# Attention heads with a lag counted in heads and extra work in the transposes' bank, GpSimd products behind two norms, and later marks in the linear attention

**Trace summary.** How to read it: one execution, slowest core, us unless ns; L and a number is a source line. 1 busy time by engine, 2 the same in 40 slices (tenths; PEclk the granted TensorE clock), 3 DMA queues, 4 the chain that set the end, 5 groups by cost and what they waited for, 6 DMA issues and landing times. The chain is left out here.

```text
span 2916.1 us, 41850 instructions
## 1 busy us (share of the span) xinstructions
PE 2366.7 (81%) x15724; PEld 1368.1 (47%) x15724; DVE 1523.5 (52%) x2621; ACT 1376.5 (47%) x2944; POOL 786.1 (27%) x373
## 2 busy tenths in 40 slices
PE   3887688878788878888888888888788888896587
PEld 2344334554355434554345543554345543554465
DVE  4332774356743576336653567435763447446733
ACT  0344235652365525754356533665256542563264
POOL 1000471015600255003630047001550029004500
PEclk7896898999999989999999999999999999897699
DMA  2110110112100120003100121001200022000101
GB/s 78 39 61 1 29 45 1 30 45 58 34 16 16 50 64 22 16 16 79 45 12 16 59 58 34 8 23 44 70 22 16 16 68 61 1 23 26 23 24 40
DMA packets 210690, 101.16 MB, mean 35 GB/s; under 512 B 137367, under 2 KB 189620, under 8 KB 210492
## 3 DMA queue, kind: packets, MB, share of 16 engines
q1 hardware_dynamic: 205052, 95.74, 12.0%
q10 hardware_dynamic: 5440, 2.75, 0.4%
HBM read 77.48 MB, written 20.99 MB: 34 GB/s over the span
## 5 line engine op out<-in xcount | busy, mean ns | idle before, releaser
L771 POOL TENSOR_TENSOR prod<-pv,mixv 128x1024 f32<-128x1024 f32 x218 | 632.9, 2933 | 256.8 <-DVE vals L1597 222.2
L1636 DVE TENSOR_REDUCE nmax<-bank 128x1 f32<-128x512 f32 x512 | 338.5, 686 | 512.9 <-PE bank L1073 512.7
L1280 ACT ACTIVATE prT<-bank 128x512 f32<-128x512 f32 x512 | 306.6, 599 | 492.4 <-PE bank L786 487.8
L713 POOL TENSOR_TENSOR rstd<-vareps,minus_half 128x4 f32<-128x4 f32 x48 | 49.4, 1029 | 1500.5 <-DVE vareps L1388 1500.5
L1293 ACT ACTIVATE pr<-bank,nmax 128x512 f32<-128x512 f32 x512 | 350.2, 687 | 85.0 <-DVE nmax L1636 84.7
L786 PE MATMUL bank<-ident,pr 128*128 128x128 f32 x2048 | 337.1, 289 | 45.3 <-ACT prT L1280 44.5
L786 PEld LDWEIGHTS bank<-ident,pr 128*128 128x128 f32 x2048 | 231.3, 145 | 275.4 <-issue 264.0
L1179 ACT ACTIVATE arena<-bank 128x512 f32<-128x512 f32 x256 | 152.9, 597 | 424.4 <-PE bank L902 399.0
L1485 DVE TENSOR_TENSOR arena<-bank,arena 128x512 f32<-128x512 f32 x256 | 175.3, 687 | 298.7 <-ACT arena L1179 140.2
L1110 PE MATMUL bank<-prT,vals 128*64 128x128 f32 x3584 | 253.2, 284 | 76.1 <-ACT prT L1280 76.1
L902 PE MATMUL bank<-h1T,Wg 128*128 128x512 f32 x512 | 280.6, 631 | 33.5 <-ACT arena L1179 30.6
(11 more groups left out here) (239 smaller groups left out, 3082.1 us busy)
## 6 DMA issues: line engine op xcount, KB each, us to landing
Wg<-in_L_ffn_Wg SPq DMA_DIRECT2D x64, 256.0 KB, 2.7
Wu<-in_L_ffn_Wu SPq DMA_DIRECT2D x64, 256.0 KB, 3.1
Wd<-in_L_ffn_Wd SPq DMA_DIRECT2D x64, 256.0 KB, 3.8
out_rows<-on SPq DMA_DIRECT2D x32, 512.0 KB, 2.6
onR<-out_rows SPq DMA_DIRECT2D x32, 512.0 KB, 4.1
xin<-in_L_attn_x SPq DMA_DIRECT2D x8, 256.0 KB, 5.5
mask_rows<-masko SPq DMA_DIRECT2D x8, 256.0 KB, 4.3
maskR<-mask_rows SPq DMA_DIRECT2D x8, 256.0 KB, 6.9
```

Source lines behind the costliest of these rows:

```text
L771: g.tensor_tensor(*value_piece(n), ALU.mult).then_inc(vprod_r[0], 1)
L1280: s.activation(prT[:, m % 3, :], TP[m % len(TP)][:, :], ACT.Copy).then_inc(pT_r[0], 1)
L1636: v.tensor_reduce(nmax[:, m % NPR:m % NPR + 1], S[turn % len(S)][:, :], X_AXIS, ALU.max, negate=True).then_inc(nmax_r[0], 1)
```

**Starting point.**

- median of three runs: 2916.2 us
- profiled execution, its own time: 2917.86 us
- span of its profile: 2916.1 us
- TensorE busy (products): 2366.7 us, 81%
- VectorE busy: 1523.5 us, 52%
- ScalarE busy: 1376.5 us, 47%
- GpSimd busy: 786.1 us, 27%
- mean granted TensorE clock: 0.935

**Computes.**

```python
# layer 0, attention part, for each sequence
h = layer_norm(x, norm1_g, norm1_b)
q, k = elu(q) + 1.0, elu(k) + 1.0
kv = einsum('bhnd,bhne->bhde', k, v)
z = 1.0 / (einsum('bhnd,bhd->bhn', q, k.sum(axis=2)) + EPS_ATTN)
attn_out = (einsum('bhnd,bhde->bhne', q, kv) * z) @ proj_w.T + proj_b
x = x + attn_out
x = x + gelu(layer_norm(x, norm2_g, norm2_b) @ fc1_w.T + fc1_b) @ fc2_w.T + fc2_b
# layer 0, experts
acc = sum over 8 experts of (silu(x @ wg) * (x @ wu)) @ wd
# layer 1, the attention with 16 heads
v = einsum('bthe,bted->bhtd', mix_v, proj_v)        # by top-2 gates
probs = softmax(einsum('bhid,bhjd->bhij', q * scale, k), axis=-1)
attn = einsum('bhij,bhjd->bihd', probs, v)
res = einsum('bthe,bthd,efd->bthf', mask_o, attn, Wo)  # mask_o by top-2 gates
return x + gb * res.sum(axis=2)
```

**Modification.** The lag between a head's scores, its transposes and its product with the values is counted in heads; a step with an extra does none of the lagging work. Extras go to the transposes' bank TB (F3 in the last sequence), and each use of it waits for the copy of the use before. Scores alternate over the score banks by the head's number. One semaphore for the score banks becomes several. ScalarE takes the exponential of a head ahead of the lagging copies; VectorE takes an extra's result in the extra's own step and not in the next. GpSimd waits after the power of norms 1 and 2 until VectorE has written the normed rows. `attn0` has 26 marks instead of 24, with its parts behind the first exponentials one mark later and those behind the second norm two later. One small product reads a broadcast operand instead of a scalar.

```diff
-MARKS = {"load": 1, "attn0": 24, ...
+MARKS = {"load": 1, "attn0": 26, ...
+HEAD_OF = [m if kind == "head" else N2 + k - FINISH_AT if FINISH_AT <= k < FINISH_AT + 5 else -N2 for k, (kind, m) in enumerate(HEAD_STEPS)]
+def lagging(k, lag):
+    m = HEAD_OF[k] - lag
+    return m if 0 <= m < N2 else None
+TB_USES = [use for k, step in enumerate(HEAD_STEPS)
+           for use in ([step] if step in EXTRA_AT else []) + ([("head", lagging(k, 2))] if lagging(k, 2) is not None else [])]
+        def extra_bank(b):
+            return F3 if is_last(b) else TB
...
 GpSimd, attn0
                 rstd_of(b, 1)
-                yield 14
+                g.wait_ge(ln_n[0], norm_at(b, 1) + 1)
+                yield 15
                 rstd_of(b, 2)
+                g.wait_ge(ln_n[0], norm_at(b, 2) + 1)
...
 TensorE, steps
+            def free_for(b, use):
+                n = TB_USES.index(use)
+                if use[0] == "head" and is_last(b):
+                    wait(pe, pT_r, b, use[1] - 1)
+                elif is_last(b):
+                    if EXTRA_AT[use] > 1:
+                        copied(b, EXTRAS[EXTRA_AT[use] - 2])
+                elif n:
+                    copied(b, TB_USES[n - 1])
...
-                    bank_k = S[turn % len(S)]
-                    if kind == "head":
-                        for odd in range(0 if x % 2 else 2):
-                            free(b, turn + odd)
-                    elif kind != "rest":
-                        free(b, turn)
+                    if (kind, x) in EXTRA_AT:
+                        free_for(b, (kind, x))
...
                         for odd in range(2):
-                            pe.matmul(S[(turn + odd) % len(S)][:, :], ...).then_inc(s_ps[0], 1)
+                            if x + odd >= len(S):
+                                wait(pe, pr_r, b, x + odd - len(S) + 1)
+                            pe.matmul(S[(x + odd) % len(S)][:, :], ...).then_inc(s_ps[0], 1)
...
-                    kind, m, turn = step_of(k - 2)
-                    if kind == "head":
-                        wait(pe, s_out, b, COPIED[k - 2])
-                        if m >= len(TP) or is_last(b):
-                            wait(pe, pT_r, b, m - len(TP) + 1)
+                    m = lagging(k, 2)
+                    if m is not None:
+                        wait(pe, pr_r, b, m + 1)
+                        free_for(b, ("head", m))
                         transposes(TP[m % len(TP)], ...).then_inc(p_T[0], 1)
-                    kind, m, turn = step_of(k - 3)
-                    if kind == "head" and m % 2:
+                    m = lagging(k, 3)
+                    if m is not None and m % 2:
...
 ScalarE, steps: the blocks for step_of(k - 4) and step_of(k - 2) move
 behind those for step k, and use lagging(k, 4) and lagging(k, 2)
...
 VectorE
-                v.tensor_scalar(kv[:, P:P + H0], head_of8[:, :], A0[:, P:P + 1], None, ALU.mult).then_inc(kv_r[0], 1)
+                v.tensor_tensor(kv[:, P:P + H0], head_of8[:, :], A0[:, P:P + 1].to_broadcast([P, H0]), ALU.mult).then_inc(kv_r[0], 1)
...
-                    kind, m, _ = step_of(k - 1)
+                    kind, m = step_of(k)
                     if kind == "result":
...
                     if kind == "back":
```

More of the change, by code:

```diff
@@ L51 @@
 NPT = 6
-MARKS = {"load": 1, "attn0": 24, "moe_in": 3, "experts": NE * NJ, "attn1": E1 + 6, "gates": 13,
+MARKS = {"load": 1, "attn0": 26, "moe_in": 3, "experts": NE * NJ, "attn1": E1 + 6, "gates": 13,
          "values": NQ * NT + 1}
@@ L102 @@
 STEP_AT = {step: k for k, step in enumerate(HEAD_STEPS) if step[0] != "rest"}
[L104 to L108, removed]
+EXTRAS = [step for step in HEAD_STEPS if step[0] not in ("rest", "head")]
+EXTRA_AT = {step: n + 1 for n, step in enumerate(EXTRAS)}
+HEAD_OF = [m if kind == "head" else N2 + k - FINISH_AT if FINISH_AT <= k < FINISH_AT + 5 else -N2 for k, (kind, m) in enumerate(HEAD_STEPS)]
[4 more added lines that the diff above has]
+           for use in ([step] if step in EXTRA_AT else []) + ([("head", lagging(k, 2))] if lagging(k, 2) is not None else [])]
 BUILD_AT = {STEP_AT["mixed", i] - BUILD_BEFORE: i for i in range(NT)}
@@ L115 @@
 MARKS["finish"] = (CLOSE_AT - FINISH_AT + 1) // 2
-MARKS["close"] = len(HEAD_STEPS) + 1 - CLOSE_AT
+MARKS["close"] = len(HEAD_STEPS) - CLOSE_AT
 CLOSE_BEHIND, BEGIN_BEHIND = 4, 28
@@ L157, in step_of @@
 def step_of(k):
-    return (*HEAD_STEPS[k], TURN[k]) if 0 <= k < len(HEAD_STEPS) else ("rest", 0, 0)
+    return HEAD_STEPS[k] if 0 <= k < len(HEAD_STEPS) else ("rest", 0)
 def build(nc, a, row_table, out):
@@ L429, in build @@
         keys_r = sem("keys_r", NP)
-        s_ps = sem("s_ps", NTURNS)
-        s_out = sem("s_out", NCOPIED)
+        s_ps = sem("s_ps", N2)
+        pr_r = sem("pr_r", N2)
+        extra_ps = sem("extra_ps", len(EXTRAS))
+        qs_r = sem("qs_r", 2 * NT)
+        ymT_r = sem("ymT_r", NT)
         nmax_r = sem("nmax_r", N2)
@@ L652, in heads @@
                 for i in range(NT - 1):
-                    yield mark_of(STEP_AT["back", 2 * i + 1] + 1)
+                    yield mark_of(STEP_AT["back", 2 * i + 1])
                     head_rows(b, i)
@@ L726, in attn0 @@
                 g.tensor_tensor(xg[:, :, :], x2g, xin[:, :, :], ALU.add).then_inc(xg_r[0], 1)
-                yield 24
+                yield MARKS["attn0"]
             def moe_in(b):
@@ L826, in attn0 @@
                 yield 3
-                for s in (s_out, xout_r, oa_r, pT_r):
+                for s in (pr_r, xout_r, oa_r, pT_r):
                     if sum(b) >= 3:
@@ L838, in attn0 @@
                     last.then_inc(qkv0_r[0], 1)
-                yield 7
+                yield 8
                 wait(pe, elu_r, b, 3)
@@ L845, in attn0 @@
                 last.then_inc(kv_ps[0], 1)
-                yield 9
+                yield 10
                 wait(pe, kv_r, b, 1)
@@ L852, in attn0 @@
                     last.then_inc(num_ps[0], 1)
-                yield 11
+                yield 12
                 wait(pe, att0_r, b, 1)
@@ L856, in attn0 @@
                 pe.matmul(A0[:, :], ones_row[:, :], proj_b_row[:, :, :].rearrange("o i c -> o (i c)"), start=True, stop=False, skip_group_check=True)
-                yield 12
+                yield 13
                 wait(pe, attT0_r, b, 1)
@@ L861, in attn0 @@
                 last.then_inc(proj_ps[0], 1)
-                yield 15
+                yield 17
                 ln_turn(b, 2, A1B)
-                yield 16
+                yield 18
                 pe.wait_ge(ln_evac[0], turn_at(b, 2) + 1)
@@ L874, in attn0 @@
                     if j < NJ:
-                        yield 17 + j
+                        yield 19 + j
                 last.then_inc(fc2_ps[0], 1)
-                yield 22
+                yield 24
                 wait(pe, y0_r, b, 1)
                 transposes(A0, lambda i: yS[:, i * P:(i + 1) * P]).then_inc(y0_T[0], 1)
-                yield 24
+                yield MARKS["attn0"]
             def moe_in(b):
@@ L1011, in begin @@
             def begin(b):
-                wait(pe, s_out, b, 0)
+                wait(pe, pr_r, b, 0)
                 wait(pe, xout_r, b, 0)
@@ L1033, in close, with copied @@
             def close(b):
[L1034 to L1047, removed]
+                yield from steps(b, CLOSE_AT, len(HEAD_STEPS))
+            def copied(b, use):
+                what, n = use
+                if what == "head":
+                    wait(pe, pT_r, b, n + 1)
+                elif what == "queries":
+                    wait(pe, qs_r, b, n + 1)
+                elif what == "back":
+                    wait(pe, on_r, b, n + 1)
+                elif what == "mixed":
+                    wait(pe, ymT_r, b, n + 1)
+                else:
+                    wait(pe, xout_r, b, n + 1)
+            def free_for(b, use):
[7 more added lines that the diff above has]
+                    copied(b, TB_USES[n - 1])
             def steps(b, first, end):
@@ L1069, in steps @@
                         if r == 0:
-                            wait(pe, s_out, b, COPIED[STEP_AT["queries", j]])
+                            wait(pe, qs_r, b, j + 1)
                         for odd in range(2):
                             half = slice(DS * odd, DS * odd + DS)
-                            pe.matmul(S[(turn + odd) % len(S)][:, :], qs[half, j % 3, r, :], keys[half, p, :], start=True, stop=True).then_inc(s_ps[0], 1)
+                            if x + odd >= len(S):
+                                wait(pe, pr_r, b, x + odd - len(S) + 1)
+                            pe.matmul(S[(x + odd) % len(S)][:, :], qs[half, j % 3, r, :], keys[half, p, :], start=True, stop=True).then_inc(s_ps[0], 1)
                     if kind == "back":
@@ L1076, in steps @@
                         for p in range(NJ):
-                            last = pe.transpose(bank_k[:, p * P:(p + 1) * P], oaT[:, NJ * (x % 2) + p, :], ident[:, :])
```

(70 more changed lines are left out.)

18 lines of the change are left out of this document (9 added, 9 removed).

**Estimate beforehand.** TensorE, busy 2,367 of 2,916 us, was taken to bound the kernel, so time comes only out of its gaps. Terms 48 + 42 + 3 = 93 us gave 2823 us, range 2775 to 2872 us.

**After the run.** The kernel now needs 4.3% less time.

| | before | after |
|---|---|---|
| median | 2914.4 us (4 runs, 2910.7 to 2916.9) | 2795.9 us (4 runs, 2790.9 to 2796.4) |
| ratio to before | 1 | 0.9573, 95% interval 0.9548 to 0.9598 |
| span of the profile | 2916.1 us | 2794.2 us |
| TensorE busy | 2366.7 us, 81% | 2408.3 us, 86% |
| mean granted TensorE clock | 0.935 | 0.940 |

The kernel is 118.6 us faster. The likeliest time of the forecast was 2823 us.

A forecast was written before the change was run, and what follows sets the result against it.

The forecast's parts named there:

- The hold at the norms: Second norm beside the experts: holding GpSimd's next products back returns about 6 us in each of 8 waits, about 48 us.
- The later marks: Later linear attention chain: worth little here, perhaps 3 us.
- The head pipeline, its sum: Head pipeline: 151 us of waits freed, 67 us come back, about 84 left; half of it counted, 42 us.
- 151 us of waits: Head pipeline: 66.9 us of waits for the copy, 52.2 for exponentials, 31.6 for scaled outputs should mostly go.
- the price of handing one bank over to each extra: Transposes' bank: handed over twice per extra; half of the handovers ahead of extras stay open, 67 us come back.
- The strongest way to a slower end: Transposes' bank: both handovers of every extra stay open, 269 us, about 2986 us; chance of slower by over 0.2% 0.05.

**Why the forecast came near the time, and where it was wrong.**

Two changes that take gaps away from TensorE are the main cause of the 118.6 us: the head pipeline's lag counted in heads, and GpSimd's products held back at two norms (the hold). Taken out of the changed kernel one at a time, the head pipeline (lag, extras' bank and ScalarE's order together) is worth 54.5 us (2850.4 us without it), the hold 40.6 us (2836.4 us without it) and the later marks of the linear attention 24.8 us (2820.7 us with the old ones). That adds to 119.9 us. The forecast had 42, 48 and 3 us, 93 us in all and 2823 us.

**The hold at the norms.** The mechanism was right and the size near. While GpSimd multiplied, the four products of a second norm took 7.51 us and TensorE stood 9.11 us; behind the hold they take 1.10 us and TensorE does not stand there. The forecast took 6 us for each of 8 waits, 48 us. Taken out of the changed kernel it was worth 40.6 us, and added alone to the kernel before 32.7 us (2881.0 us). The expert stages did gain more than the forecast said, 50 and 57 us. But behind them the head stages and the tail were 12 us longer in the first case, and with the hold alone the head stages 19 us longer. The step that was missing is that return. With the hold alone it is the clock: in the head stages TensorE's products at the lower of its two levels came to 124.4 us instead of 85.3 us, and half of the 39 us more, an estimate, is 20 us. In the first case the same reading gives 8 us in the tail (74.8 us of products at the lower level against 59.2 us), where 7.4 us were lost; the other 5 us stay open. A first norm, four products in 3.62 us in one stage before the change and 1.11 us after it, was helped too, and the forecast did not count it.

That VectorE's `tensor_scalar` from SBUF to SBUF can have to wait for GpSimd, and its reductions do not, is stated in the Trainium skill, "SBUF — State Buffer", section "Who interferes with whom": the two engines share a pair of ports, which `tensor_scalar` takes in its two-port modes, the instruction that comes first has it for its whole length, and on Trainium2 `tensor_reduce` never needs it. By that rule, the trace agrees: the longest product of a norm took 2.85 us before the change, about one GpSimd product (2.93 us on average), and 0.34 us in the median; the reductions of the values took 1.20 to 1.22 us each, all of them.

**The later marks.** The forecast gave them 3 us and they measured 24.8 us. This is the term that was mis-sized most. The forecast gave no working for it, and it leaves out what the marks cover: with the old marks TensorE again waited 21.3 us for norms beside the experts, against 4.1 us. A delay of 7.5 us on VectorE left a gap of 9.11 us in TensorE with the old marks and one of 6.22 us with the new ones, in kernels that both lack the hold, but differ in the head pipeline too. How much of the 24.8 us is the norm and how much the exponentials' chain was not measured.

**The head pipeline, its sum.** Forecast 42 us, measured 54.5 us. That nearness is partly luck, as the terms inside were not so. The forecast said that lag and bank together free 151 us of waits, that half of the handovers of the transposes' bank ahead of an extra (67 us) come back, and it then halved the 84 us left, for which it gave no reason. With the copies ahead of the exponential, the lag alone gained 81 us (2850.4 to 2769.2 us), and lag and bank together 125.6 us (2724.8 us). The new order of ScalarE then gave 71 us back (2795.9 us).

**The step that failed: the new waits were put down to the single bank.** The forecast foresaw waits for the copy that frees the transposes' bank, as the price of handing one bank over to each extra, and put 67 us on them. In the middle of the program (300 to 2400 us) they came to 72.6 us ahead of extras, near that term. But the transposes themselves waited 69.0 us for the same copy, against 40.3 us before, and the forecast had nothing for that. And neither wait is the price of the bank alone. With ScalarE's old order and the same extras in the same bank the waits ahead of extras fall from 86.9 to 53.4 us over the whole, those ahead of transposes from 84.0 to 20.2 us, and the kernel is 71 us faster. The difference came from a line of the change that the forecast did not speak of: ScalarE takes a head's exponential ahead of the lagging copy, and stands 402.5 us (instead of 84.7 us) for the maximum while the copy that TensorE wants is ready to be made.

**The strongest way to a slower end** was that both handovers of every extra stay open, 2986 us. It did not come about in the change, and half of it does with the lag in steps. There the bank alone cost 80 us (2930.6 us against 2850.4): the handover behind an extra stayed open in 133 waits, 129 us, and the one ahead of it in 26 waits, 20 us. In the changed kernel with the lag in steps and ScalarE's new order the time was 3087.1 us. Counting the lag in heads is what makes the shared bank bearable: in the step of an extra no transposes follow it, and the next head's scores cover the emptying.

**The clock.** The forecast left it out, and it worked both ways. By the granted clock of the whole trace, TensorE was busy with products at 1.2 instead of 2.4 GHz for 75.6 us in the expert stages before the change and for 21.0 us after it, and in the stretches between them for 85.3 us before and 133.7 us after. A product takes about twice as long at the lower level (four score products 2.08 us against 1.13 us), so half of each difference is an estimate of its price: about 27 us gained in the expert stages and 24 us lost between them. That the two nearly cancel in the sum is luck.

It also tells why the stretches between look untouched (1419.3 and 1419.4 us), though the pipeline saves 28.5 us in them. With everything but the pipeline changed they took 1447.9 us, 28.6 us more than before, and the products at the lower level in them came to 140.6 us, 55 us more than before, which is worth about 28 us. In the head stage looked at, after gaps of TensorE where the expert stage ends, the lower level lasted 3.4 us before and 17.1 us after. No run held the clock fixed, so this rests on the traces' numbers and their agreement.

**What to carry to other kernels.**

On an engine that works in order, put first the piece whose input is ready and that a scarce buffer waits for, and last the one that still waits for another engine: the order of ScalarE's copies and its exponential was worth 71 us here. Count the lag of a software pipeline in the work items that own the buffers, and not in steps that other work can fill; sharing a buffer pays (44 us) only once the lag is right, and costs (80 us) before. Before a gain is read off one stage, take each part out by itself: stages pass delays on, and a stage of unchanged length can hide a gain and a loss.

**What the runs showed of the hardware.**

- After gaps of TensorE in nearly the same places, it stayed at the lower level for 3.4 us in one kernel and for 17.1 us in the other, and in the second it was busy for 13.6 of those 17.1 us. A gap's price is not its length alone: here about 7 us of slower products stood behind it.
- A product of two SBUF tensors on VectorE suffers from GpSimd as the norm does. Of the 38 of them with the values, the 17 that ran clear of GpSimd's instructions before the change took 1.92 to 1.94 us, and the 21 beside them up to 4.20 us. After the change all 38 ran beside GpSimd, and their median rose from 2.05 to 3.29 us. That is not the hold's doing in the changed kernel: without it the median is 3.26 us.
